# Cross-attention with four softmaxes: the quarters of transposes regrouped into pairs

## What was changed

Before, the quarters 0 to 3 of a slot mostly stood apart, with a job between each two. Now quarters 0 and 1 stand together and quarters 2 and 3 stand together, in every slot, and the jobs keep their order among themselves. ScalarE's copies of the quarters, and the copies that empty the banks of the jobs, are put in the same order. Nothing else is changed: the instructions, their shapes, the two banks for the quarters and the two for the jobs, and all waits are those of before.

```diff
--- before.py
+++ after.py
@@ -690,14 +690,14 @@
                     if live(g + 1, G):
                         evacuate(g + 1, ("q", 0))
                     copy_pT(g, n, 0)
+                    copy_pT(g, n, 1)
                     if live(g, G):
                         evacuate(g, ("v", 0))
-                    copy_pT(g, n, 1)
                     if live(g + 1, G):
                         c_high(g + 1, 0)
-                    copy_pT(g, n, 2)
                     if live(g, G):
                         evacuate(g, ("v", 1))
+                    copy_pT(g, n, 2)
                     copy_pT(g, n, 3)
                 if n == 2:
                     if live(g - 1, G):
@@ -732,13 +732,12 @@
                         x_high(g + 2, 0)
                         x_high(g + 2, 1)
                     copy_pT(g, n, 0)
+                    copy_pT(g, n, 1)
                     if live(g, G):
                         oT_high(g, 0)
                         oT_high(g, 1)
                     if live(g + 1, G):
                         evacuate_third(g + 1, 0)
-                    copy_pT(g, n, 1)
-                    if live(g + 1, G):
                         evacuate_third(g + 1, 1)
                         evacuate_values(g + 1)
                     copy_pT(g, n, 2)
@@ -1124,52 +1123,50 @@
                     if live(g, G):
                         context_last(g, 3)
                     transpose_p(g, n, 0)
+                    transpose_p(g, n, 1)
                     if live(g, G):
                         context_first(g, 4)
-                    transpose_p(g, n, 1)
-                    if live(g, G):
                         context_last(g, 4)
                     transpose_p(g, n, 2)
+                    transpose_p(g, n, 3)
                     project(g, 0)
-                    transpose_p(g, n, 3)
                 if n == 1:
                     values(g, n, 2)
                     values(g, n, 3)
                     if live(g + 1, G):
                         query(g + 1, 0)
                     transpose_p(g, n, 0)
+                    transpose_p(g, n, 1)
                     if live(g, G):
                         turn_values(g, 0)
-                    transpose_p(g, n, 1)
                     project(g, 1)
-                    transpose_p(g, n, 2)
                     if live(g, G):
                         turn_values(g, 1)
+                    transpose_p(g, n, 2)
                     transpose_p(g, n, 3)
                 if n == 2:
                     if live(g + 1, G):
                         query(g + 1, 1)
                     transpose_p(g, n, 0)
+                    transpose_p(g, n, 1)
                     if live(g + 1, G):
                         context_first(g + 1, 0)
-                    transpose_p(g, n, 1)
-                    if live(g + 1, G):
                         context_last(g + 1, 0)
                     transpose_p(g, n, 2)
+                    transpose_p(g, n, 3)
                     project(g, 2)
-                    transpose_p(g, n, 3)
                 if n == 3:
                     if live(g + 1, G):
                         query(g + 1, 2)
                         context_first(g + 1, 1)
                     transpose_p(g, n, 0)
+                    transpose_p(g, n, 1)
                     if live(g + 1, G):
                         context_last(g + 1, 1)
-                    transpose_p(g, n, 1)
                     project(g, 3)
-                    transpose_p(g, n, 2)
                     if live(g, G):
                         turn_values(g, 2)
+                    transpose_p(g, n, 2)
                     transpose_p(g, n, 3)
                 if n == 4:
                     values(g, n, 0)
```

## The computation

```python
q = _heads(hidden_states @ to_q_w)
h_txt = _sdpa(q, _heads(ehs_txt @ to_k_w), _heads(ehs_txt @ to_v_w))                 # tokens 0:77
h_obj = _sdpa(q, _heads(ehs_obj @ to_k_object_w), _heads(ehs_obj @ to_v_object_w))   # 77:81
h_oth = _sdpa(q, _heads(ehs_oth @ to_k_others_w), _heads(ehs_oth @ to_v_others_w))   # 81:85
h_ip = _sdpa(q, _heads(ehs_ip @ to_k_ip_w), _heads(ehs_ip @ to_v_ip_w))              # 85:128
out = _merge(h_txt) + _merge(h_obj) + _merge(h_oth) + _merge(h_ip)
out = out @ to_out_w + to_out_b
out = out + residual
```

## The kernel as it stood

| | before |
|---|---|
| median of 3 runs | 1491.36 us |
| the profiled execution's own time | 1491.34 us |
| its span | 1489.5 us |
| TensorE matmul, busy | 1457.3 us (98%) |
| TensorE weight load, busy | 1294.7 us (87%) |
| VectorE, busy | 1277.6 us (86%) |
| ScalarE, busy | 1130.4 us (76%) |
| GpSimd, busy | 1033.3 us (69%) |
| granted TensorE clock, mean | 0.996 of full |

### Profiler output for the unedited kernel

One profiled execution on the slowest core, in us unless ns is written; L12 is line 12 of the kernel. 1 busy time (PEld: TensorE's weight loads), 2 busy tenths in 40 slices (PEclk: granted clock), 3 DMA queues, 4 the chain that ended last, 5 costly groups with the idle time before them and its releaser, 6 DMA issues.

```text
span 1489.5 us, 45024 instructions
## 1 busy us (share of the span) xinstructions
PE 1457.3 (98%) x15928; PEld 1294.7 (87%) x15928; DVE 1277.6 (86%) x1747; ACT 1130.4 (76%) x1926; POOL 1033.3 (69%) x1065
## 2 busy tenths in 40 slices
PE   7989999999999999999999999999999999999996
PEld 3578999989999999989998899999999999888995
DVE  2498888889888889888888988888988888898894
ACT  2267887887787887788787778788778878777874
POOL 1367767677767767676767776776767676777664
PEclk9999999999999999999999999999999999999999
DMA  8155455455445455545445544545554544554542
GB/s 293 52 197 198 172 209 188 165 209 211 175 182 203 176 196 198 203 168 212 185 167 210 209 178 182 203 175 197 198 203 163 216 183 167 211 205 169 198 155 96
DMA packets 111136, 278.36 MB, mean 187 GB/s; under 512 B 16449, under 2 KB 61954, under 8 KB 111106
## 3 DMA queue, kind: packets, MB, share of 16 engines
q1 hardware_dynamic: 111106, 277.95, 50.9%
HBM read 88.71 MB, written 23.51 MB: 75 GB/s over the span
## 4 chain that ended last, share of the span: by engine, by line
POOL 51%; issue 33%; PE 10%; DMA 2%; POOLq 1%; ACT 1%; SPq 1%; DVE 0%; ACTq 0%
POOL probs L430 29%; POOL oT L440 6%; POOL c L411 5%; POOL x_lo L419 4%; POOL probs L433 4%; PE ring_ps L892 2%; POOL k_T L463 1%; PE job_ps L1093 1%; POOL vT L476 1%; PE job_ps L941 1%; PE ring_ps L1060 1%; PE s_ps L1018 1%; PE job_ps L952 1%; PE ring_ps L1078 1%; DMA probs_r<-probs 1%
## 5 line engine op out<-in xcount | busy, mean ns | idle before, releaser
L430 POOL TENSOR_TENSOR probs<-probs,rl 128x1232 f32<-128x1232 f32 (+1 forms) x318 | 574.9, 1830 | 109.7 <-DVE rl L802 109.7
L617 ACT ACTIVATE pT<-ring_ps 128x512 f32<-128x512 f32 x640 | 380.0, 600 | 162.4 <-PE ring_ps L1060 153.3
L759 DVE TENSOR_REDUCE m_seg<-s_ps 128x16 f32<-128x1232 f32 x320 | 355.8, 1154 | 143.0 <-PE s_ps L1018 141.6
L773 DVE TENSOR_TENSOR probs<-s_ps,m_seg 128x1232 f32<-128x1232 f32 x320 | 354.0, 1149 | 0.0
L791 DVE TENSOR_REDUCE l_seg<-probs 128x16 f32<-128x1232 f32 x320 | 352.5, 1144 | 0.0
L1060 PE MATMUL ring_ps<-ident_r,probs_r 128*128 128x128 f32 x2528 | 312.3, 249 | 12.2 <-DMA probs_r<-probs 7.8
L600 ACT ACTIVATE probs<-probs 128x2048 f32<-128x2048 f32 x160 | 306.3, 1915 | 1.1 <-DVE probs L777 1.0
L941 PE MATMUL job_ps<-c,w 128*128 128x312 f32 x1860 | 303.9, 312 | 0.3 <-issue 0.3
L1060 PEld LDWEIGHTS ring_ps<-ident_r,probs_r 128*128 128x128 f32 x2528 | 279.1, 141 | 24.3 <-issue 7.5
L941 PEld LDWEIGHTS job_ps<-c,w 128*128 128x128 f32 x1860 | 268.2, 188 | 12.3 <-issue 12.3
L419 POOL TENSOR_TENSOR x_lo<-x_raw,x_hi 128x512 fp32r<-128x512 f32 x93 | 118.2, 1283 | 159.0 <-ACT x_hi L594 159.0
(11 more groups left out here) (73 smaller groups left out, 1500.4 us busy)
## 6 DMA issues: line engine op xcount, KB each, us to landing
probs_r<-probs SPq DMA_DIRECT2D x316, 512.0 KB, 2.9
c_in<-in_cT SPq DMA_DIRECT2D x32, 960.0 KB
x_raw<-in_xT SPq DMA_DIRECT2D x32, 768.0 KB, 4.4
x_res<-in_x SPq DMA_DIRECT2D x128, 160.0 KB, 3.1
out<-y_all SPq DMA_DIRECT2D x128, 160.0 KB, 2.9
small<-small_scratch SPq DMA_DIRECT2D x31, 80.0 KB, 4.4
small_scratch<-pT SPq DMA_DIRECT2D x1, 2400.0 KB, 10.2
small_k<-small_scratch SPq DMA_DIRECT2D x62, 4.0 KB, 3.6
```

What stands on the lines that cost most here:

```text
L430: pool.tensor_tensor(pr[:, :, a:e], pr[:, :, a:e], r[:, :, s:s + 1].broadcast_to((P, UH, e - a)), ALU.mult)
L617: act.activation(pT[:, h:h + QH, :], ring[:, :].rearrange("p (h s) -> p h s", h=QH), ACT.Copy)\
L759: dve.tensor_reduce(m_seg[:, :, k:k + 1], s_heads[:, :, a:e], axis=AX.X, op=ALU.max).then_inc(max_reduced, 1)
L773: dve.tensor_tensor(pr[:, :, a:e], s_heads[:, :, a:e], m_seg[:, :, k:k + 1].broadcast_to((P, UH, e - a)), ALU.subtract)
```

## Timing with the edit

Change in run time: +0.64%.

The changed kernel takes 1501.09 us (median of 4 runs, 1500.54 to 1501.45) against 1491.09 us for the kernel before in the same rounds: a ratio of 1.0064, with a 95% interval of 1.0052 to 1.0076. The profiled span grew from 1489.5 to 1499.7 us. The granted clock is 0.995 after 0.996, and such a difference is far too small for the loss: the one run of the changed kernel at 0.997 took 1501.16 us, as long as the others.

The account below looks back on a forecast made before the run. TensorE was taken to bound the kernel: 1491.4 us plus 4 to 6 us of waits in slot 3, less a little for fewer switches between transposes and jobs, gave 1494.5 us, with a range of 1483 to 1504 us.

Parts of the forecast that it names:

- TensorE bounds the kernel: Whole kernel: TensorE is busy for 1457.3 of 1489.5 us, while ScalarE, VectorE and GpSimd have spare time.
- The wait in slot 3: Turn of values 2 waits for key job 1's bank: at least 0.12 us, about 31 times, 4 to 6 us.
- The lead time: Slot 3: the turn would like to start 2.53 us after the start of key job 1's last part.
- The other slots have slack of 0.3 us or more: Slots other than slot 3: slack of 0.3 us or more was found there against waits.
- The seams neither gain nor lose: Nine new pairs in each of 32 groups: joining quarters gains or loses nothing, some 5 us either way.
- a little less for fewer switches: Last term of the sum: a little time taken off for fewer switches between transposes and jobs on TensorE.
- The error of 0.02 us a seam: Allowance for each joining of quarters: give or take 0.02 us, some 5 us either way over all groups.
- A quarter takes 0.29 us ahead of a plain fp32 job and 0.41 us ahead of an fp32r job: TensorE, quarters between two jobs: time set by the job that comes next, 0.35 us on average.
- 0.80 us for the old pair: Eight transposes already together before the change: 0.80 us against 0.46 us for a single quarter, so a joined quarter adds 0.34.
- The other side: Switching into and out of transposes costs TensorE 0.03 us; nearly 290 fewer give back 9 us: 1486 us; chance faster 0.27.

## Looking back

### Why the prediction was right, and where it was off

The main cause of the loss of 10.0 us is one wait of TensorE in slot 3, 31 times over, of 0.15 to 0.20 us each except in the first group, where it grew from 0.7 to 1.3 us. The turn of values 2, three transposes on TensorE, needs the PSUM bank that ScalarE is still emptying of key job 1, a projection of the context to keys. Before, a quarter of transposes stood between the key job and the projection and another between the projection and the turn, and both covered the emptying: the turn started 0.57 us after the bank was free. The change moved one ahead of the key job and the other behind the turn. With the order of slot 3 alone put back the kernel took 1495.66 us instead of 1501.09, and with the new order in slot 3 alone 1497.83 instead of 1491.05.

The time of 1501.1 us lies inside the range of 1483 to 1504 us, and slower had the largest chance. But the range held times well below and well above the kernel before, and the forecast rise was 3.1 us (1491.4 to 1494.5) where 10.0 us came. The mechanism of the wait was right; that the whole fell inside the range owes something to the width of the range.

- **TensorE bounds the kernel, and ScalarE's spare time doesn't protect it.** This held. ScalarE is busy for 74% of the span, yet 0.43 us more of its time at this one place (a copy made in four parts) made the kernel 15.2 us slower, and 0.20 us less (half of a copy left out) made it 7.1 us faster, at 1493.98 us.
- **The wait in slot 3, 0.12 us by the rows and perhaps 0.2 us with signalling, 4 to 6 us in all.** This held, at the upper end. The projection's stretch, from its start to the turn's, was 1.59 us against 1.44 us where the bank was free, and the slot grew from 8.61 to 8.80 us, which is 5.7 us over 30 slots and 6.2 us with the first group. The lead time was right too: the turn wanted to start some 2.53 us after the key job's last part, and in the trace the bank was released 2.65 us after it (724.54 against 721.89). For signalling the working had no row; the turn started 0.05 us after the recorded end of the last copy.
- **It is the bank and not the pairs.** With both pairs kept and the turn put behind the second of them, so that the transposes cover the emptying, the kernel took 1494.77 us and slot 3 8.625 us.
- **The other slots have slack of 0.3 us or more.** In the four other slots no median grew by more than 0.04 us, so no repeated wait came up there. The slack was a little smaller than said: in slot 1 a turn also follows a projection directly, and its bank was free 0.24 us before.
- **The seams neither gain nor lose, and then "a little less for fewer switches".** This step failed. It is the term of the sum that was mis-sized, and it had the wrong sign. The wait of 4 to 6 us on 1491.4 us makes 1495.4 to 1497.4 us; to come to 1494.5 us, some 1 to 3 us were taken off for fewer switches, with no row for such a gain. Instead the seven seams in slots 0, 1, 2 and 4 cost 0.04, 0.03, 0.02 and 0.02 us for each group, on average 0.016 us a seam and 3.4 us in all. With slot 3 put back, 4.2 us remained over the kernel before (ratio 1.0023, interval 1.0013 to 1.0032), and 2.6 to 3.4 us in the two other kernels without the wait. The error of 0.02 us a seam that was allowed for was the right size.
- **A quarter takes 0.29 us ahead of a plain fp32 job and 0.41 us ahead of an fp32r job.** The two times are right, but they belong to the job that went before the quarter, not to the one that comes next. In slot 2 of the kernel before, a quarter stands between two fp32r jobs and takes 0.30 us (706.15 to 706.45). After the change a pair takes 0.64 us behind an fp32r job and 0.76 us behind a plain one. Also, 0.80 us for the old pair was the length of its record; to the start of the scores it was 0.78 us. The average price of a quarter was hardly touched by either.
- **The other side, a gain of 0.03 us a seam.** On balance no slot shows it. Single joins do gain: in slots 0 and 2 the last part of the key job has a stretch of 1.05 us right behind the first part, and had 1.12 us behind a quarter. But the projection there takes 1.48 to 1.49 us to the scores, where it took 1.40 us to a quarter, and in slot 1 the turn takes 0.37 us to the projection, where it took 0.27 us to a quarter. The sums are a loss in every one of the four slots.

One slot 1 near the end accounts for the last 0.9 us: TensorE waited 1.20 us there for the DMA copy of the probabilities, and 0.28 us before. The length of that slot varied from 9.40 to 10.49 us between kernels with the same slot 1, so it isn't shown to belong to the change.

No seam was moved alone. The 3.4 us are read from the lengths of slots, and why one join costs more than another stays open.

### What to carry to other kernels

When work is regrouped on the engine that bounds a kernel, ask of every piece moved what it was covering: here each quarter used another bank, and so hid the emptying of the bank that the next job needed. Take the consumer's earliest start and the release of its buffer from one common event. If the release comes later even by a tenth of a microsecond, count it once for each pass of the loop. If a regrouping is wanted, keep one piece that needs nothing from the late engine right ahead of the job that reuses the bank.

### What the runs showed of the hardware

- TensorE's modelled ends hide short stalls. 30 stalls of 0.15 to 0.20 us left no row in the list of waits; the one row listed, of 1.3 us, is that of the first group. TensorE's busy time even rose, by 8.4 us, of which 3.1 us went away again when the order of slot 3 was put back (1465.7 to 1462.6 us). When the stall was made 0.45 us longer, all 31 were listed, with 14.9 us. Starts are what to measure.
- A bank's release reaches TensorE fast: the turn started 0.04 to 0.06 us after the recorded end of the last copy, with a stall of under 0.2 us and with one of 0.6 us alike.
- ScalarE's copies of a PSUM bank follow each other after 0.56 us for 128x480, 0.36 us for 128x240 and about 0.25 us for 128x120 (0.99 us for four). An estimate from these: about 0.15 us of each is fixed, as the same data in four parts costs 0.43 us more, for three more copies.
- Eight fp32r transposes of 128x128 that stand together take 0.64 us behind an fp32r job and 0.76 us behind a plain fp32 job, and 0.79 to 0.81 us ahead of the scores, at a granted clock of 0.995. Four, with a job after them, take 0.29 to 0.30 us behind an fp32r job and 0.41 to 0.44 us behind a plain one.
